# Attention of a language-model tower: the spread of the inverse denominators in two F32R parts, behind the key and value product

## The chip, the cores and the metric

One core of a Trainium2 chip. The metric is the device time of one execution of the whole program in microseconds (us), as the median of repeated runs. One execution is also recorded by the hardware profiler, and the rows below are from it.

## The reference, cut to what matters

A tower of one layer over 16 sequences of 128 tokens, width 512: a token table, attention, and a feed-forward part. The attention, which the change is in, has 16 heads of 32 in 4 groups that share keys and values:

```python
q = (x @ Wq + bq)...; k = (x @ Wk + bk)...; v = (x @ Wv + bv)...
xq = rope(q); xk = rope(k)                     # rounded to bfloat16
qk = einsum('bhtd,bhsd->bhts', xq, xk)
qk = where(causal, qk, -inf)
attn = softmax(qk, axis=-1) * 512 ** (-0.5)
o = einsum('bhts,bhsd->bhtd', attn, xv)
return o @ Wo + bo
```

The softmax's division is done late: the kernel sums the exponentials (the denominators), takes the inverse, and multiplies the value product by it.

## The kernel before

Three phases follow each other: `token_table_phase`, `attention_phase`, `feed_forward_phase`. The attention phase runs 16 steps, one for each sequence n; each engine has its own program, written out by hand, in which it takes its instructions in order and waits on semaphores. Two steps at the start and two at the end are written out, the others are a loop (`pairs`). The work is software-pipelined: in step n, TensorE (PE) does

1. `scores(n)`, then `project_q(n + 1)` (the query product, 12 F32R matmuls of 512 columns);
2. `values(n - 1)`: the denominators by small matmuls with ones into `ps_den[:, 0]` (L981), then the value product into `ps_o` (L986);
3. `spread_inverse(n - 1)` (L993): the inverse denominators `rden`, one row for each head, are spread over the 32 rows of that head by four F32 matmuls with a 0/1 matrix `spread`, into `ps_den`;
4. `project_kv(n + 1)` (L915, 12 F32R matmuls of 256 columns into `ps_x1`);
5. `transpose_max(n)` (L957), `scores_t(n)` (a mask, L938, and the transposed scores, L964), `transpose_x(n + 2)` (L909, into `ps_x1`), `subtract_max(n)` (L970);
6. `output(n - 1, r)`, 12 F32R matmuls of 512 columns (L1000), with `transpose_qk(n + 1)` ahead of the last three.

Around the change these waits matter. VectorE (DVE) takes the reciprocal (`invert`, L800) once the denominators are there (`den_mm`); PE's spread waits for it (`rden_done`). ScalarE (ACT) copies the spread result (`store_scale`, L652); DVE scales the value product with it (`output`, L806); ACT rounds that to F32R (`round_output`, L657), and DVE forms the remainder (`split_output`, L812). On DVE, `store_kv` (L741 and L742, k and v out of `ps_x1`) is queued behind `output`; on ACT, `store_nmt` (L642, the transposed maxima) is queued behind `round_output`. PE's `transpose_x(n + 2)` waits for `kv_out` (L742), and its `subtract_max(n)` for `nmt_out` (L642). DVE's `residual` (L819) waits for the output product, and the next maxima are behind it.

Splitting into F32R parts is used elsewhere in the kernel already: x, its weights, and the output are kept as a high part (rounded to F32R) and a low part (the remainder), and products are summed over the parts.

The first step has no `values`, `spread_inverse` and `output`; the last two have no `transpose_x`; the last has no `project_kv`. After the last step PE does `values(15)`, `spread_inverse(15)` and `output(15)`.

Of the kernel before, what the change touches and what calls it, by code (L numbers as in the profile page):

```python
# [481 lines left out]
def attention_phase(nc, table, ids, wqkv_hi, wqkv_lo, wo_hi, wo_lo, bq, bk, bv, bo, rope_dram, ident, identb,  # L482
# [10 lines left out]
    with ExitStack() as ctx:  # L493
# [24 lines left out]
        nm_s = sb("nm_s", [P, REP, NG, HD], BF16)  # L518
        nm_t = sb("nm_t", [P, REP, T], BF16)
        p = sb("p", [P, NG, REP, T])  # L520
        rden = sb("rden", [P, T])
        scale = sb("scale", [P, REP, T])
        o_f = sb("o_f", [P, REP, T])
        o_hi = sb("o_hi", [P, REP, T], F32R)
# [22 lines left out]
        nmt_mm, nmt_out = sem("nmt_mm"), sem("nmt_out")  # L547
        st_mm, p_done = sem("st_mm"), sem("p_done")
        den_mm, rden_done, spread_mm, scale_done = sem("den_mm"), sem("rden_done"), sem("spread_mm"), sem("scale_done")
        pv_mm, o_done, ohi_done, olo_done = sem("pv_mm"), sem("o_done"), sem("ohi_done"), sem("olo_done")  # L550
        y_mm, bo_done, h_done = sem("y_mm"), sem("bo_done"), sem("h_done")
        h_st, h_agg, h_std_done = sem("h_st"), sem("h_agg"), sem("h_std_done")
# [70 lines left out]
        @block.scalar  # L623
        def _(act):
            def deviations(n0, n1, done):
                act.wait_ge(var_done, done)
                nc.scalar.activation(std1[:, n0:n1], mean1[:, n0:n1, 1], ACT.Sqrt).then_inc(std_done, 1)

            def project_x(n):
                act.wait_ge(xt_mm, n + 1)  # L630
                wait(act, kv_mm, n)
                nc.scalar.copy(x_hi[:], ps_x1[:].rearrange("p (k t) -> p k t", t=T)).then_inc(xhi_done, 1)

            def store_qkt(n):
                act.wait_ge(qkt_mm, n + 1)
                wait(act, st_mm, 2 * n)
                nc.scalar.copy(qk_t[:], x2_bf[:, 0:REP + 1]).then_inc(qkt_out, 1)

            def store_nmt(n):
                act.wait_ge(nmt_mm, n + 1)  # L640
                wait(act, st_mm, 2 * n)
                nc.scalar.copy(nm_t[:], max_bf).then_inc(nmt_out, 1)  # L642

            def exps(n, half):
                act.wait_ge(st_mm, 2 * n + (half + 1))
                wait(act, pv_mm, n)
                nc.scalar.activation(half_of(p, half), half_of(ps_s, half), ACT.Exp).then_inc(p_done, 1)

            def store_scale(n):
                act.wait_ge(spread_mm, n + 1)  # L650
                wait(act, o_done, 2 * n)
                nc.scalar.copy(scale[:], ps_den[:]).then_inc(scale_done, 1)  # L652

            def round_output(n, half):
                act.wait_ge(o_done, n * 2 + (half + 1))
                wait(act, y_mm, n)
                nc.scalar.copy(half_of(o_hi, half), half_of(o_f, half)).then_inc(ohi_done, 1)  # L657

            def norm(n):
                act.wait_ge(xt_mm, n)  # L660
                if isinstance(n, int) and n in (2, 4):
                    act.wait_ge(shift_done, n // 2)
                nc.scalar.activation(xn[:], h[:, n], ACT.Identity, bias=shift1[:, bass.ds(n, 1)],  # L663
                                     scale=rstd1[:, bass.ds(n, 1)]).then_inc(xn_done, 1)

            def step(n, b):
                if isinstance(n, int) and n == 1:
                    deviations(4, NB, 4)
                if has_second(n):
                    norm(n + 2)  # L670
                if not is_first(n):
                    store_scale(n - 1)
                    for half in range(2):
                        round_output(n - 1, half)
                store_nmt(n)
                if has_second(n):
                    project_x(n + 2)
                for half in range(2):
                    exps(n, half)
                if not is_last(n):  # L680
                    store_qkt(n + 1)

            deviations(0, 1, 1)
            project_x(0)
            deviations(1, 2, 2)
            project_x(1)
            deviations(2, 4, 3)
            store_qkt(0)
            pairs(act, NB, step)
            act.wait_ge(h_agg, NB - 1)  # L690
            nc.scalar.activation(h_std[:, 0:NB - 2], h_mean[:, 0:NB - 2, 1], ACT.Sqrt).then_inc(h_std_done, 1)
            store_scale(NB - 1)
            for half in range(2):
                round_output(NB - 1, half)

        @block.vector
        def _(dve):
# [99 lines left out]

            def invert(n):
                dve.wait_ge(den_mm, n + 1)
                nc.vector.reciprocal(rden[:], ps_den[:, 0]).then_inc(rden_done, 1)  # L800

            def output(n, half):
                dve.wait_ge(pv_mm, n + 1)
# [17 lines left out]
            def step(n, b):  # L821
                maxima(n)
                split_max(n)
                if isinstance(n, int) and n < 2:
                    statistics(4 + 8 * n, 8 + 8 * n)
                    if n == 1:
                        add_epsilon(4, NB)
                if not is_last(n):
                    store_q(n + 1)
                if not is_first(n):  # L830
                    invert(n - 1)
                if isinstance(n, int) and n == 1:
                    inverse_deviations(4, NB, 4)
                    shift(4, NB, 4)
                if not is_last(n):
                    rotate_sin(n + 1)
                    rotate_query(n + 1)
                if not is_first(n):
                    for half in range(2):
                        output(n - 1, half)  # L840
                if not is_last(n):
                    store_kv(n + 1, 1 - b)
                if not is_first(n):
                    for half in range(2):
                        split_output(n - 1, half)
                if not is_last(n):
                    turn_key(n + 1)
                    rotate_key(n + 1)
                if is_first(n):
                    statistics(8, 12)  # L850
                if has_second(n):
                    split_x(n + 2)
                second = not isinstance(n, int) or n > 1
                if second:
                    dve.wait_ge(h_done, n - 1)
                    nc.vector.bn_stats(h_stats[:, n - 2], h[:, n - 2]).then_inc(h_st, 1)
                if not is_first(n):
                    residual(n - 1)
# [26 lines left out]
            dve.wait_ge(h_agg, NB - 2)  # L885
            nc.vector.tensor_scalar(h_mean[:, 0:NB - 2, 1], h_mean[:, 0:NB - 2, 1], LN_EPS, None, ALU.add).then_inc(h_agg, 1)
            invert(NB - 1)
            for half in range(2):
                output(NB - 1, half)
            for half in range(2):  # L890
# [10 lines left out]
        def _(pe):  # L901
# [17 lines left out]
            def project_kv(n):  # L919
                pe.wait_ge(xlo_done, n + 1)  # L920
                product(ps_x1[:, 0:2 * KV], D, NQKV, kv_mm)
# [30 lines left out]
            def transpose_max(n):  # L952
                pe.wait_ge(nm_step, n * 4 + 4)
                if not is_last(n):
                    pe.wait_ge(q_out, n + 2)
                for r in range(REP):
                    last = nc.tensor.transpose(max_bf[:, r], nm_s[:, r].rearrange("p g d -> p (g d)"), identb[:])  # L957
                last.then_inc(nmt_mm, 1)
# [31 lines left out]
            def spread_inverse(n):  # L990
                pe.wait_ge(rden_done, n + 1)
                for r in range(REP):
                    last = nc.tensor.matmul(ps_den[:, r], spread[:, r].rearrange("p g d -> p (g d)"), rden[:], start=True, stop=True)  # L993
                last.then_inc(spread_mm, 1)

            def output(n, r):
# [8 lines left out]
            def step(n, b):  # L1005
                scores(n)
                if not is_last(n):
                    project_q(n + 1)
                if not is_first(n):
                    values(n - 1, 1 - b)  # L1010
                    spread_inverse(n - 1)
                if not is_last(n):
                    project_kv(n + 1)
                transpose_max(n)
                scores_t(n)
                if has_second(n):
                    transpose_x(n + 2)
                subtract_max(n)
                for r in range(REP):
                    if r == REP - 1:  # L1020
                        if not is_last(n):
                            transpose_qk(n + 1)
                        pe.wait_ge(p_done, 2 * n + 2)
                    if not is_first(n):
                        output(n - 1, r)
# [3 lines left out]
            project_q(0)  # L1029
            transpose_x(1)  # L1030
            transpose_qk(0)
            pe.wait_ge(consts, 2)
            pairs(pe, NB, step)
            values(NB - 1, (NB - 1) % 2)
            spread_inverse(NB - 1)
# [496 lines left out]
```

## Time and profile before

| | |
|---|---|
| time before, median of 3 runs | 787.52 us (787.04 to 789.56) |
| the profiled execution | 789.2 us, of which 787.4 us are the span from first to last instruction |
| mean granted clock of TensorE | 0.963 |
| busy: PE, DVE, ACT, POOL | 715.9, 511.7, 364.2, 189.5 us |
| spread matmuls (L993) | 128 records, from 194.1 to 396.1 us |

The attention stage lies between about 150 and 403 us of the span. In the rows, an engine's time is busy time; a row of the timeline gives the start, the length, the engine and the line, and in square brackets how long that engine was idle before and who ended it. PEld is PE's weight load, which runs beside its matmuls. POOL is GpSimd. A row with x8 merges eight instructions.

### The profile page before, as it was taken

What the parts mean: (1) busy time and instruction counts of PE and PEld (TensorE: products, weight loads), DVE (VectorE), ACT (ScalarE), POOL (GpSimd) and SP (SyncE); (2) the same over time, 40 slices, a digit from 0 to 9 for tenths busy, and PEclk for the clock granted to TensorE, in tenths of its full rate; (3) what the DMA queues carried; (4) which work ended last, traced back from release to release, by engine and by line L of the source; (5) the groups of instructions that cost most, each with busy time, mean ns of one, the idle gap of its engine ahead of it and who ended that gap; (6) DMA issues with size and microseconds to landing.
All of it is one profiled execution on the core that took longest, in us unless ns stands there. A gap on an engine that the chain in (4) does not pass through costs nothing. (4 is left out here: it accounts for less than half of the span.)

```text
span 787.4 us, 14012 instructions
## 1 busy us (share of the span) xinstructions
PE 715.9 (91%) x4613; PEld 386.5 (49%) x4621; DVE 511.7 (65%) x879; ACT 364.2 (46%) x523; POOL 189.5 (24%) x160
## 2 busy tenths in 40 slices
PE   8999999276999999999769775899999999999997
PEld 4444444154667666666444333344444444444443
DVE  2777678478687787878555777885346552755761
ACT  5676577213535344343434554465127641666320
POOL 4000000551121211111006764244103420244000
PEclk9999999677999999999899996899999999999999
DMA  8577964440000000000001110000010001000011
GB/s 254 185 215 256 249 213 153 144 122 11 1 1 0 0 1 0 0 0 1 1 27 54 53 53 28 0 1 0 13 41 0 0 1 40 15 0 0 0 53 54
DMA packets 25758, 44.11 MB, mean 56 GB/s; under 512 B 5216, under 2 KB 7040, under 8 KB 25728
## 3 DMA queue, kind: packets, MB, share of 16 engines
q1 hardware_dynamic: 24448, 39.52, 16.0%
q0 software_dynamic: 1280, 4.20, 1.8%
q8 instruction: 18, 0.29, 0.2%
q14 instruction: 12, 0.10, 0.0%
HBM read 31.12 MB, written 12.58 MB: 56 GB/s over the span
## 5 line engine op out<-in xcount | busy, mean ns | idle before, releaser
L445 PE MATMUL p_row<-h,act_t 128*128 128x512 f32 x256 | 114.7, 596 | 0.0
L1173 POOL TENSOR_TENSOR wqkv_raw<-wqkv_raw 128x512 f32<-128x512 f32 x56 | 82.2, 1468 | 84.0 <-ACT wqkv_raw L1233 83.1
L1459 PE MATMUL ps_gate<-x_hi,w_gu_t 128*128 128x512 f16 x256 | 98.1, 383 | 3.0 <-ACT wqkv_raw L1228 1.6
L1459 PE MATMUL ps_gate<-x_lo,w_gu_t 128*128 128x512 f16 x256 | 98.0, 383 | 0.0
L1459 PE MATMUL ps_up<-x_hi,w_gu_t 128*128 128x512 f16 x256 | 97.0, 379 | 0.0
L1459 PE MATMUL ps_up<-x_lo,w_gu_t 128*128 128x512 f16 x256 | 97.0, 379 | 0.0
L1321 DVE TENSOR_TENSOR hid<-ps_up,wqkv_raw 128x512 f32 (+1 forms) x64 | 44.2, 691 | 77.5 <-ACT wqkv_raw L1228 38.5
L445 PEld LDWEIGHTS p_row<-h,act_t 128*128 128x128 f32 x256 | 47.1, 191 | 51.0 <-issue 51.0
L1233 ACT ACTIVATE wqkv_raw<-hid 128x512 f32 (+1 forms) x64 | 40.3, 630 | 60.0 <-DVE hid L1321 59.3
L1219 ACT CAST hn_hi<-hn_f 128x512 f32 (+1 forms) x64 | 39.2, 615 | 29.2 <-DVE hn_f L1286 25.2
L652 ACT COPY scale<-ps_den 128x512 f32<-128x512 f32 x16 | 9.4, 587 | 92.7 <-PE ps_den L993 92.7
L610 POOL TENSOR_TENSOR h<-h,bo_bc 128x512 f32 (+1 forms) x16 | 20.6, 1288 | 128.2 <-ACT xn L663 94.0
L915 PE MATMUL ps_x<-wqkv_hi,x_hi 128*128 128x256 f32 (+1 forms) x128 | 48.5, 379 | 1.4 <-DVE x_lo L730 1.4
L1409 PE MATMUL ps_y<-w_proj_t,hn_lo 128*128 128x512 bf16 x128 | 48.5, 379 | 0.3
L1286 DVE TENSOR_TENSOR hn_f<-hid,inv 128x512 f32<-128x512 f32 x64 | 47.0, 745 | 1.0 <-DVE inv L1374 1.0
L1291 DVE TENSOR_TENSOR hn_lo<-hn_f,hn_hi 128x512 f32 (+1 forms) x64 | 44.4, 703 | 3.9 <-ACT hn_hi L1219 3.9
L1409 PE MATMUL ps_y<-w_proj_t,hn_hi 128*128 128x512 bf16 x122 | 46.2, 379 | 0.0
L915 PE MATMUL ps_x<-wqkv_hi,x_lo 128*128 128x256 f32 (+1 forms) x128 | 45.5, 355 | 0.0
L915 PE MATMUL ps_x<-wqkv_lo,x_hi 128*128 128x256 f32 (+1 forms) x128 | 45.3, 354 | 0.0
L1459 PEld LDWEIGHTS ps_gate<-x_hi,w_gu_t 128*128 (+1 forms) x256 | 25.3, 99 | 34.4 <-issue 2.0
L1459 PEld LDWEIGHTS ps_gate<-x_lo,w_gu_t 128*128 (+1 forms) x256 | 25.3, 99 | 30.7 <-issue 2.2
L1459 PEld LDWEIGHTS ps_up<-x_hi,w_gu_t 128*128 (+1 forms) x256 | 25.1, 98 | 30.5 <-DVE hid L1321 0.3
(189 smaller groups left out, 1412.4 us busy)
## 6 DMA issues: line engine op xcount, KB each, us to landing
h<-in_L_ffn_w_gate_up_dram SPq DMA_DIRECT2D x16, 512.0 KB, 7.1
token_table<-h SPq DMA_DIRECT2D x32, 256.0 KB, 3.7
h<-in_L_tok_W_dram SPq DMA_DIRECT2D x7, 1024.0 KB, 8.3
qp_raw<-in_L_ffn_w_proj_dram SPq DMA_DIRECT2D x8, 512.0 KB, 3.7
out_dram<-wo_raw SPq DMA_DIRECT2D x16, 256.0 KB, 2.0
b_bc<-in_L_tok_b_dram SPq DMA_DIRECT2D x8, 256.0 KB, 6.1
h<-in_L_tok_W_dram SPq DMA_DIRECT2D x4, 256.0 KB, 4.0
wqkv_raw<-in_L_attn_Wq_dram SPq DMA_DIRECT2D x1, 1024.0 KB, 7.3
```

Of the source, the lines that this page charges most:

```text
L445: last = nc.tensor.matmul(p_row[:, j % 2], act_t[:, c % 2, m, j * P:(j + 1) * P], w2[:, c % 2, m], start=(m == 0), stop=(m == KD - 1))
L610: nc.gpsimd.tensor_tensor(h[:, n], h[:, n], bo_bc[:], ALU.add).then_inc(bo_done, 1)
L652: nc.scalar.copy(scale[:], ps_den[:]).then_inc(scale_done, 1)
L915: last = nc.tensor.matmul(out, x[:, k], w[:, k, c0:c1], start=(k == 0 and i == 0), stop=(k == KD - 1 and i == 2))
L1173: nc.gpsimd.tensor_tensor(acc, acc, sq[:, b], ALU.add).then_inc(acc_done, 1)
L1219: nc.scalar.copy(hn_hi[:, j], hn_f[:, b]).then_inc(hnhi_done, 1)
L1233: nc.scalar.activation(sq[:, b], hid[:, j], ACT.Square).then_inc(sq_done, 1)
L1286: nc.vector.tensor_tensor(hn_f[:, b], hid[:, j], inv[:], ALU.mult).then_inc(hn_done, 1)
L1291: nc.vector.tensor_tensor(hn_lo[:, j], hn_f[:, b], hn_hi[:, j], ALU.subtract).then_inc(hnlo_done, 1)
L1321: nc.vector.tensor_tensor(hid[:, j], ps_up[:, b], gate[:, b], ALU.mult).then_inc(hid_done, 1)
L1409: last = nc.tensor.matmul(ps_y[:, n % 2], x[:, j, t * T:(t + 1) * T], w_proj_t[:, j], start=(j == 0 and x is hn_hi), stop=(j == JF - 1 and ...
L1459: last = nc.tensor.matmul(bank[:, b], w_gu_t[:, k, bass.ds(col, P)], x[:, m % 2, k], start=(k == 0 and x is x2_hi), stop=(k == KD - 1 and ...
```

## The change

The spread matrix gets a copy in F32R, `spread_r`, made once by ACT. After the reciprocal, DVE forms `rden_hi`, the inverse rounded to F32R, and `rden_lo`, the remainder (`split_inverse`). PE spreads both with F32R matmuls that add up in `ps_den`, eight in place of four F32 ones. On PE, `spread_inverse(n - 1)` stands behind `project_kv(n + 1)` and no longer ahead of it. PE's wait for the constants ahead of the steps is now one for the copy.

```diff
+        spread_r = sb("spread_r", [P, REP, NG * HD], F32R)
         rden = sb("rden", [P, T])
+        rden_hi = sb("rden_hi", [P, T], F32R)
+        rden_lo = sb("rden_lo", [P, T], F32R)
...
             deviations(2, 4, 3)
+            act.wait_ge(consts, 2)
+            nc.scalar.copy(spread_r[:], spread[:].rearrange("p r g d -> p r (g d)")).then_inc(spread_ready, 1)
             store_qkt(0)
...
             def invert(n):
                 dve.wait_ge(den_mm, n + 1)
-                nc.vector.reciprocal(rden[:], ps_den[:, 0]).then_inc(rden_done, 1)
+                nc.vector.reciprocal(rden[:], ps_den[:, 0]).then_inc(rden_step, 1)
+
+            def split_inverse(n):
+                dve.wait_ge(rden_step, 2 * n + 1)
+                wait(dve, spread_mm, n)
+                nc.vector.tensor_copy(rden_hi[:], rden[:]).then_inc(rden_step, 1)
+                dve.wait_ge(rden_step, 2 * n + 2)
+                nc.vector.tensor_tensor(rden_lo[:], rden[:], rden_hi[:].bitcast(F32), ALU.subtract).then_inc(rden_done, 1)
...
                 if not is_first(n):
                     invert(n - 1)
+                    split_inverse(n - 1)
...
             invert(NB - 1)
+            split_inverse(NB - 1)
...
             def spread_inverse(n):
                 pe.wait_ge(rden_done, n + 1)
                 for r in range(REP):
-                    last = nc.tensor.matmul(ps_den[:, r], spread[:, r].rearrange("p g d -> p (g d)"), rden[:], start=True, stop=True)
+                    for part in (rden_hi, rden_lo):
+                        last = nc.tensor.matmul(ps_den[:, r], spread_r[:, r], part[:], start=(part is rden_hi), stop=(part is rden_lo))
                 last.then_inc(spread_mm, 1)
...
                 if not is_first(n):
                     values(n - 1, 1 - b)
-                    spread_inverse(n - 1)
                 if not is_last(n):
                     project_kv(n + 1)
+                if not is_first(n):
+                    spread_inverse(n - 1)
                 transpose_max(n)
...
-            pe.wait_ge(consts, 2)
+            pe.wait_ge(spread_ready, 1)
             pairs(pe, NB, step)
```

## Rows read from the trace of the kernel before

**Rows 1.** The page, its line of busy times, shares and instructions.

```profile
PE 715.9 (91%) x4613; PEld 386.5 (49%) x4621; DVE 511.7 (65%) x879; ACT 364.2 (46%) x523; POOL 189.5 (24%) x160
```

**Rows 2.** Stretches: length, busy PE, PEld, DVE, ACT, POOL, then PEclk, DMA, GB/s.

```profile
303.50:317.00 13.50, 13.28 (x154) 9.24 (x154) 10.63 (x24) 5.64 (x9) 2.46 (x3) 1.00 0.00 0
```

**Rows 3.** Timeline of a middle step: values, reciprocal, spread, next product.

```profile
314.84 1.08 PE L981 MATMUL ps_den<-p,den_ones 128*32 128x128 f32 x32
...
315.74 1.04 PE L986 MATMUL ps_o<-p,v 128*32 128x512 f32 x8
...
315.99 0.96 DVE L800 RECIPROCAL rden<-ps_den 128x128 f32<-128x128 f32 x1
...
317.00 1.16 PE L993 MATMUL ps_den<-rden,spread 128*128 128x128 f32 x8 [0.22 <-DVE rden L800]
...
317.91 0.37 PE L915 MATMUL ps_x<-wqkv_hi,x_hi 128*128 128x256 f32 x1
```

**Rows 4.** Timeline of the same step, the chain behind the spread.

```profile
318.28 0.59 ACT L652 COPY scale<-ps_den 128x512 f32<-128x512 f32 x1 [6.30 <-PE ps_den L993]
...
319.42 0.40 PE L957 MATMUL ps_x<-identb,nm_s 128*128 128x128 bf16 x4
...
319.94 0.28 DVE L742 TENSOR_TENSOR v<-ps_x,bqkv 128x128 f32<-128x128 f32 x1
...
320.17 0.58 ACT L642 COPY nm_t<-ps_x 128x512 bf16<-128x512 bf16 x1
...
320.44 0.66 PE L909 MATMUL ps_x<-ident,xn 128*128 128x128 f32 x4
...
321.03 0.40 PE L970 MATMUL ps_s<-nm_t,ones 32*128 32x512 bf16 x4
```

**Rows 5.** Timeline, end of that step and the next one's denominators.

```profile
324.90 0.69 DVE L819 TENSOR_TENSOR h<-ps_den,h 128x512 f32 x1 [1.86 <-PE ps_den L1000]
...
328.37 1.08 PE L981 MATMUL ps_den<-p,den_ones 128*32 128x128 f32 x32
```

**Rows 6.** Timeline, two successive F32R weight loads at the head of the output.

```profile
321.35 0.19 PEld L1000 LDWEIGHTS ps_den<-wo_hi,o_hi 128*128 128x128 f32 x1 [0.23 <-issue]
...
321.46 0.19 PEld L1000 LDWEIGHTS ps_den<-wo_hi,o_lo 128*128 128x128 f32 x1
```

**Rows 7.** Timeline, two small dependent instructions of VectorE.

```profile
314.29 0.21 DVE L790 CAST nm_s<-negmax 128x16 bf16<-128x16 f32 x1
...
314.54 0.18 DVE L792 TENSOR_TENSOR nm_rest<-negmax,nm_s 128x16 f32<-128x16 f32 x1
```

**Rows 8.** Timeline, step n = 14, which transposes no further x.

```profile
374.73 0.39 PE L970 MATMUL ps_s<-nm_t,ones 32*128 32x512 bf16 x4
...
374.10 0.58 ACT L642 COPY nm_t<-ps_x 128x512 bf16<-128x512 bf16 x1
```

**Rows 9.** Timeline, step n = 15 and the last output behind it.

```profile
383.32 1.42 PE L993 MATMUL ps_den<-rden,spread 128*128 128x128 f32 x8 [2.06 <-DVE rden L800]
...
387.18 0.61 PE L970 MATMUL ps_s<-nm_t,ones 32*128 32x512 bf16 x4 [0.89 <-ACT nm_t L642]
...
398.48 0.50 PE L1000 MATMUL ps_den<-wo_hi,o_hi 128*128 128x512 f32 x1 [2.09 <-DVE o_lo L812]
...
386.55 0.58 ACT L642 COPY nm_t<-ps_x 128x512 bf16<-128x512 bf16 x1
```

**Rows 10.** Timeline, the spread of step n = 1.

```profile
194.08 1.16 PE L993 MATMUL ps_den<-rden,spread 128*128 128x128 f32 x8 [1.35 <-DVE rden L800]
```

**Rows 11.** Timeline, GpSimd's spread matrix and ScalarE's first store of q and k.

```profile
151.90 0.72 POOL L599 TENSOR_SCALAR_AFFINE_SELECT spread<-spread 128x512 f32<-128x512 f32 x1
...
167.68 0.69 ACT L637 COPY qk_t<-ps_x 128x640 bf16<-128x640 bf16 x1 [2.91 <-PE ps_x L931]
```

**Rows 12.** Stretches with little PE work, columns as in rows 2.

```profile
384.00:386.00 2.00, 2.00 (x29) 1.09 (x27) 0.56 (x2) 0.68 (x2) 0.00 (x0) 0.52 0.03 8
...
396.00:398.00 2.00, 0.39 (x4) 0.20 (x2) 0.76 (x3) 1.03 (x3) 0.00 (x0) 1.00 0.00 0
```

More of the change, by code:

```diff
@@ L549, in attention_phase @@
         den_mm, rden_done, spread_mm, scale_done = sem("den_mm"), sem("rden_done"), sem("spread_mm"), sem("scale_done")
+        rden_step, spread_ready = sem("rden_step"), sem("spread_ready")
         pv_mm, o_done, ohi_done, olo_done = sem("pv_mm"), sem("o_done"), sem("ohi_done"), sem("olo_done")
```

## The prediction

> **What bounds the kernel now.** I read the page first: TensorE (PE) is busy 715.9 us of 787.4 [rows 1]. The change touches only the attention stage, so next came the table by stretches: in one attention step of 13.5 us PE is busy 13.28 us at a granted clock of 1.00 [rows 2]. That says PE bounds the stage, but not whether it does so by its own work or by a chain that happens to fit under it; only the timeline of one step tells that. The denominators' products of two successive steps start at 314.84 and 328.37, so a step lasts 13.53 us [rows 3, 5]. Inside it PE waits in one place that the profile names: the spread starts at 317.00, when VectorE's (DVE) reciprocal (315.99 + 0.96 = 316.95) is done, 0.22 us after the modelled end of the value product [rows 3]. Everywhere else PE seems full. But what the spread releases should be followed too. It is: its copy by ScalarE (ACT) at 318.28, then the scaling of the output by DVE, then on DVE the copy of v, ending 319.94 + 0.28 = 320.22, and on ACT the copy of the maxima, ending 320.17 + 0.58 = 320.75. PE's transposes of the next x need the copied v (they overwrite its PSUM bank) and start at 320.44; the subtraction of the maxima needs the copied maxima and starts at 321.03 [rows 4]. So this chain stands only 0.22 and 0.28 us ahead of PE. A wait that was really met ends sooner: at the 16th step PE starts 387.18, 0.05 us after the maxima are copied (386.55 + 0.58), as it starts 0.05 us after the reciprocal [rows 3, 9]. The chain's slack is therefore about 0.17 to 0.23 us, and I take 0.2. The spread is the head of a chain that almost sets the step, and this change moves that head.
>
> **Part 1, the order on PE.** The spread goes behind the key and value product. First its new start. The value product starts at 315.74 and lasts 1.04 us as modelled; each record is 0.59 us, of which 1.04 - 0.59 = 0.45 is what one of its two waves occupies, so the array is free near 315.74 + 2 x 0.45 = 316.64 [rows 3]. The key and value product takes from 317.91 to the next group at 319.42, so 1.51 us [rows 3, 4]. It would start at about 316.7 and the spread at 318.2, against 317.00: **1.2 us later** (1.1 if nothing lies between the groups). What PE gains is the hole, 0.3 us; what the chain loses is 1.2 us. Until the copy of v and of the maxima PE has only the transposes of the maxima, the mask and the first scores, as before, so it then stands. The transposes of x can start 0.05 us after v, at 320.22 + 1.2 + 0.05 = 321.5 against 320.44, about 1.0 later; what follows takes PE's own time, as now. The DVE and ACT work behind it moves along: DVE waits 1.86 us for PE before its residual today [rows 5], so the residual and the maxima stay PE's.
> So each of the 12 steps n = 2 to 13 grows by 1.2 - 0.2 = 1.0 us: **12.0 us**. At n = 14 no x is left to transpose, and the maxima's copy ends 374.10 + 0.58 = 374.68 with PE starting at 374.73, no slack at all [rows 8]: **1.2 us**.
>
> **Part 2, the split of the inverse.** DVE gets two 128x128 instructions. The like one takes 0.28 us (the copy of v [rows 4]), and a dependent one starts 0.04 us behind its predecessor (314.29 + 0.21 to 314.54 [rows 7]): 2 x 0.28 + 2 x 0.04 = 0.64 us. From 316.95 that gives 317.59, 0.6 us before the spread's turn at 318.2, so in the 13 steps above it costs nothing; if the product in front were gone, it would cost 0.64 - 0.3 and more. Behind it on DVE are queued the rotation of the query, then the output; the rotation slides 0.64, the output waits for the scale, which comes 1.2 later, so nobody sees it.
> It shows where DVE is late or no product stands between. At n = 1 the spread starts at 194.08 after a wait of 1.35 us for the reciprocal [rows 10]: the product now lies in that wait, the spread starts 0.64 later, less the slack of 0.2: **0.45 us**. At n = 15 there is no next product; PE waited 2.06 us for the reciprocal, then 0.89 for the maxima [rows 9]: **0.64 us**. After the last step PE waited 2.09 us for the split output, at the end of the same chain [rows 9]: **0.64 us**.
>
> **Part 3, the matmuls of the spread.** Four F32 matmuls leave, each of which the profile shows as two records; eight F32R ones of 128 columns come. Before, the spread took 317.91 - 317.00 = 0.91 us, eight records of 0.11 [rows 3]. No F32R matmul under 256 columns is in the trace. What bounds it from below is the weight load: two successive F32R weight loads stand 0.11 us apart when the second has nothing else to wait for (321.35 and 321.46) [rows 6]. Eight of them are 0.88 us, so I take the length **unchanged**. Bounds: with no limit but the columns, half of the key and value product's 1.51/12 = 0.126 us each, 0.50 in all, 0.4 less; and if 128 columns of F32R cost what an F32 matmul costs (two records, 0.22), 1.8 us, 0.9 more. Either acts on all 16 spreads, as they head the chain.
> The Trainium skill ("TensorE: Matmul & The Clock Gate", "Back-to-back issue gap") has pairs of load and matmul at 128 columns follow every 81 ns or so. By that figure, as an estimate, the spread would take 0.65 us and the whole would come 16 x 0.24 = 3.8 us lower; I rest on the load spacing.
>
> **Part 4, the constant.** ACT rounds the spread matrix once, about 0.59 us like its other 512-wide copies [rows 4], ahead of the first store of q and k, before which it stands idle for 2.91 us [rows 11]; the matrix itself was made at 151.90 + 0.72. PE waits for the copy at a place that is behind this. Nothing; if that cover were gone, 0.6 us once.
>
> **Sum.** 12.0 + 1.2 + 0.45 + 0.64 + 0.64 = 14.9 us. The profiled execution took 789.2 us (787.4 of span and 1.8 around it), so 804.1 by its measure; the median before is 787.5, 1.7 lower, and on it the forecast is 787.5 + 14.9 = **802.4 us**.
>
> **Rivals.**
> *Short F32R matmuls cost what F32 ones do* (the change doesn't lighten the spread but doubles it). Against it: the load spacing. For it: no row of that shape. Price 16 x 0.9 = 14.4: 817 us. Chance 0.18.
> *The spread is halved.* The columns alone count, 16 x 0.4 = 6.4 us back: 796 us. For it: an F32R matmul of 512 or 256 columns follows the next at the columns' pace. Chance 0.10. The Trainium skill ("FP8 and Floating Point Precision", "TensorE Precision Notes") counts four passes for true FP32, which eight reduced ones would halve; the trace agrees for the F32 part, as four matmuls take 0.91 us.
> *The granted clock falls in the new stall.* PE would stand some 1.2 us in every step. At n = 15, after the wait of 2.06 us, the clock was 0.52 from 384 to 386; but at 396 to 398 PE was busy only 0.39 of 2 us and had 1.00 [rows 9, 12]. At the half clock the spread took 1.42 instead of 1.16 us [rows 3, 9], and I estimate some 2 us for such a step in which half the work runs so: 12 x 2.3 = 28, 830 us. Chance 0.05.
> *Faster: the chain has more slack than I read.* Its place is the wait of the transposes for v. If that slack were over 1.2 us instead of 0.2, PE's own sum would count: the hole of 0.3 and the halved spread of 0.4, 14 x 0.7 = 10 us less, 778 us. It would decide from a slack of 0.9 or so; against it stand the 0.22 and 0.28 us of rows 4. Chance 0.04.
> *About the same:* this slack partly there, 788 us, chance 0.03.
>
> **How the numbers follow.** My forecast has 0.60. With 0.10 below and 0.18 above it the range must reach both neighbours: 795 to 818 leaves out about 0.12. Its own range is 799 to 806 (new start 1.1 to 1.3 later, slack 0.15 to 0.25). A change of 0.3%, 2.4 us, is about what a measurement of this kernel can tell. Slower: 0.60 + 0.18 + 0.10 + 0.05 = 0.93; same 0.03; faster 0.04.
>
> **What would show it.** Step length 14.5 us instead of 13.53. No wait before the spread for n = 2 to 14, with DVE's remainder done 0.6 us before it; a new wait of about 1.1 us before the transposes of x, ended by the copy of v; the maxima's copy 1.2 us later after the value product. Spread records 0.11 us apart (0.06 or 0.22 for the rivals). Clock 1.00 through the steps. If the transposes start without a wait, the theory of the chain is wrong.

## The result and the profile after

The changed kernel takes 805.7 us (802.96 to 807.65, 4 runs) against 787.6 us before (787.04 to 789.56): a ratio of 1.022 with a 95% interval of 1.018 to 1.026, 18.1 us slower. Its four runs differ by the clock granted to TensorE (PE): 0.956 on the mean in the two above 807 us, 0.963 and 0.960 in those at 803.0 and 804.2. The profiled one is at 807.65, with a span of 805.9.

The page of the changed kernel, its line of busy times [rows 1]:

```profile
PE 718.4 (89%) x4613; PEld 386.9 (48%) x4621; DVE 517.4 (64%) x911; ACT 364.7 (45%) x524; POOL 189.6 (24%) x160
```

PE has 2.5 us more work as modelled in a span that is 18.5 longer, and VectorE (DVE) 5.7, so PE's own added work is not what the time went into; whether DVE's is, the timeline has to tell. One middle step, timeline of the changed kernel (start, length, engine, line; L996 and L1001 are the value products, L806 the reciprocal, L811 and L813 the split, L1009 the spread; it answers to [rows 3, 4, 5]):

```profile
294.80 1.08 PE L996 MATMUL ps_den<-p,den_ones 128*32 128x128 f32 x32
...
295.69 1.04 PE L1001 MATMUL ps_o<-p,v 128*32 128x512 f32 x8
...
295.94 0.96 DVE L806 RECIPROCAL rden<-ps_den 128x128 f32<-128x128 f32 x1
296.94 0.32 DVE L811 CAST rden_hi<-rden 128x128 fp32r<-128x128 f32 x1
297.29 0.29 DVE L813 TENSOR_TENSOR rden_lo<-rden,rden_hi 128x128 fp32r<-128x128 f32 x1
...
298.15 0.22 PE L1009 MATMUL ps_den<-rden_hi,spread_r 128*128 128x128 f32 x1
298.15 0.19 PEld L1009 LDWEIGHTS ps_den<-rden_lo,spread_r 128*128 128x128 f32 x1
...
298.26 0.19 PEld L1009 LDWEIGHTS ps_den<-rden_hi,spread_r 128*128 128x128 f32 x1
...
298.99 0.40 PE L972 MATMUL ps_x<-identb,nm_s 128*128 128x128 bf16 x4
299.27 0.59 ACT L656 COPY scale<-ps_den 128x512 f32<-128x512 f32 x1 [7.32 <-PE ps_den L1009]
...
300.91 0.28 DVE L748 TENSOR_TENSOR v<-ps_x,bqkv 128x128 f32<-128x128 f32 x1
...
301.14 0.58 ACT L646 COPY nm_t<-ps_x 128x512 bf16<-128x512 bf16 x1
...
301.34 0.63 PE L924 MATMUL ps_x<-ident,xn 128*128 128x128 f32 x4 [1.26 <-DVE v L748]
...
301.90 0.39 PE L985 MATMUL ps_s<-nm_t,ones 32*128 32x512 bf16 x4
...
305.78 0.69 DVE L832 TENSOR_TENSOR h<-ps_den,h 128x512 f32 x1 [1.84 <-PE ps_den L1016]
```

Counted from the denominators' product, the spread starts at 3.35 us where it started at 2.16, with no wait, and the split is done 0.57 us before it (297.29 + 0.29). The copy of v ends at 6.39 instead of 5.38, that of the maxima at 6.92 instead of 5.91, and PE, which had no wait there, now stands 1.26 us for it. The transposes of x start at 6.54 instead of 5.60. The wait is there in all of the 12 steps, in turn 1.18 and 1.26 us, and once more at n = 1 with 1.09 (the longest in the row below, 3.4 us, is that of the first step, which was there before). The waits of the changed kernel (engine and line, what it waited for, us in all, times, longest):

```profile
PE ps_x L924 <- DVE v L748: 19.1, 14, 3.4
...
PE ps_den L1009 <- DVE rden_lo L813: 4.7, 3, 2.7
```

Where the 18.5 us of span lie, from the starts of the same instructions in both traces. The kernel before:

```profile
186.48 2.29 DVE L782 TENSOR_REDUCE negmax<-ps_s 128x16 f32<-128x2048 f32 x1 [2.31 <-PE ps_s L948]
...
206.65 1.08 PE L981 MATMUL ps_den<-p,den_ones 128*32 128x128 f32 x32
...
368.97 1.08 PE L981 MATMUL ps_den<-p,den_ones 128*32 128x128 f32 x32
...
393.08 1.08 PE L981 MATMUL ps_den<-p,den_ones 128*32 128x128 f32 x32 [0.87 <-DVE h L819]
...
404.24 0.86 PE L1397 MATMUL ps_sum<-ident,wo_raw 128*128 128x128 f32 x4 [2.72 <-DVE wo_raw L1272]
```

The changed kernel:

```profile
208.37 1.08 PE L996 MATMUL ps_den<-p,den_ones 128*32 128x128 f32 x32
...
381.19 1.08 PE L996 MATMUL ps_den<-p,den_ones 128*32 128x128 f32 x32
...
392.60 1.08 PE L996 MATMUL ps_den<-p,den_ones 128*32 128x128 f32 x32 [0.18 <-DVE h L832]
...
406.91 1.08 PE L996 MATMUL ps_den<-p,den_ones 128*32 128x128 f32 x32 [0.88 <-DVE h L832]
...
421.06 0.66 PE L1414 MATMUL ps_sum<-ident,wo_raw 128*128 128x128 f32 x4 [2.73 <-DVE wo_raw L1289]
```

Each number is a difference of two such starts (the first row is a start, the last what is left of the span); all are us.

| stretch | before | after | more | forecast |
|---|---|---|---|---|
| to the maxima of n = 1 (DVE) | 186.48 | 187.54 | 1.06 | 0 |
| from there to the denominators in n = 2 | 20.17 | 20.83 | 0.66 | 0.45 |
| 12 steps to those in n = 14 | 162.32 | 172.82 | 10.50 | 12.0 |
| to those in n = 15 | 10.35 | 11.41 | 1.06 | 1.2 |
| to the last ones | 13.76 | 14.31 | 0.55 | 0.64 |
| to the first transposes of the feed-forward | 11.16 | 14.15 | 2.99 | 0.64 |
| to the end | 383.16 | 384.84 | 1.68 | 0 |

The last stretch of the attention is the one that stands out. Stretches of the changed kernel (columns as in [rows 2]), behind the last spread:

```profile
412.00:414.00 2.00, 1.16 (x3) 0.97 (x4) 1.69 (x5) 0.66 (x2) 0.00 (x0) 0.50 0.00 0
414.00:416.00 2.00, 2.00 (x7) 1.52 (x5) 0.00 (x0) 0.00 (x0) 0.00 (x0) 0.50 0.00 0
416.00:418.00 2.00, 2.00 (x6) 1.32 (x4) 0.00 (x0) 0.00 (x0) 0.00 (x0) 0.50 0.00 0
```

The output products there ran at the half level, 1.2 GHz; from 208 to 396 us, over the twelve steps, the granted clock was 1.00 throughout. In the kernel before, PE waited as long ahead of the last output products (2.09 us) and the clock was 1.00 [rows 9, 12]. At n = 15 it fell in both kernels.

### The profile page after: what moved, and what is told of

It is laid out like the page before. It is cut to its first block and busy times, and to the rows that moved or that the text cites. A ratio compares the mean times of both kernels' runs of the same rounds, so it can differ in the third digit from the quotient of the medians.

```text
span 805.9 us, 14060 instructions
## 1 busy us (share of the span) xinstructions
PE 718.4 (89%) x4613; PEld 386.9 (48%) x4621; DVE 517.4 (64%) x911; ACT 364.7 (45%) x524; POOL 189.6 (24%) x160
## 5 line engine op out<-in xcount | busy, mean ns | idle before, releaser
L1245 ACT ACTIVATE wqkv_raw<-ps_gate 128x512 f32<-128x512 f32 x64 | 37.9, 593 | 5.4 <-PE ps_gate L1476 5.2
```

The costliest lines, as they stand in the source:

```text
L1245: nc.scalar.activation(gate[:, b], ps_gate[:, b], ACT.Silu).then_inc(silu_done, 1)
```

## The experiments

The theory of the chain: the spread heads a chain over ScalarE (ACT) and DVE to the copies of v and of the maxima, and moving it later moves them. The rival of the work: what was added (two DVE instructions, eight F32R matmuls) costs, and the order only fills PE's hole. The rival of the clock: the new stall lowers the granted clock. The kernel before was timed again beside the experiments: 789.15 us in the median of 13 runs beside the order, the split, the freed copies and the split done twice, and 787.55 us of 23 runs beside the others. Each ratio is to the one beside it; a difference of times to the changed kernel (805.7 us) goes over two series and is good to a microsecond or two. The traces are of one execution each.

### One part alone: the order

```diff
                     values(n - 1, 1 - b)
-                    spread_inverse(n - 1)
                 if not is_last(n):
                     project_kv(n + 1)
+                if not is_first(n):
+                    spread_inverse(n - 1)
```

> The kernel before with one part of the change alone: the spread stands behind the key and value product, still as four F32 matmuls of the unsplit inverse. Chain theory (the spread heads a chain through ACT and DVE to the copies of v and of the maxima, with 0.2 us of slack): the step grows from 13.53 to about 14.45 us, PE waits 1.2 us for the copy of v before its transposes of x; n = 1, n = 15 and the end pay nothing, as there is no split: about 12.5 us more than before, 800 us. Rival, work theory (the added DVE and F32R work costs, the new order only fills PE's hole of 0.3 us): 14 x 0.3 = 4 us less than before, 783 us.

Measured: 801.8 us (797.69 to 805.14), ratio 1.015 (1.010 to 1.020) to before. A middle step lasts 14.48 us. Its timeline:

```profile
291.26 1.08 PE L981 MATMUL ps_den<-p,den_ones 128*32 128x128 f32 x32
...
294.62 1.05 PE L993 MATMUL ps_den<-rden,spread 128*128 128x128 f32 x8
...
297.88 0.63 PE L909 MATMUL ps_x<-ident,xn 128*128 128x128 f32 x4 [1.30 <-DVE v L742]
```

The order by itself makes the whole of the longer step, with the same wait for the copy of v (1.30 us). Its twelve steps make 11.4 us more than before. With the split on top the step is 0.08 shorter (14.40); of that, 0.05 goes with the spread itself, as the eight F32R matmuls take 0.84 us up to the next group where the F32 ones take 0.89 in this place.

### The other part alone: the split

```diff
                 if not is_first(n):
                     values(n - 1, 1 - b)
+                    spread_inverse(n - 1)
                 if not is_last(n):
                     project_kv(n + 1)
-                if not is_first(n):
-                    spread_inverse(n - 1)
```

(against the changed kernel)

> The changed kernel with the old order on PE: the inverse is split in two F32R parts, and the spread stands right behind the value product. Chain theory: the spread starts 0.65 us later than before and is 0.07 shorter, less 0.2 of slack: 0.4 us in each of the 12 loop-like steps (13.9 us a step), 0.6 us at n = 1, 14, 15 and at the end, together some 7 us more than before, 794 us. Work theory: nearly all of the loss is here, 800 us or more.

Measured: 804.1 us (802.9 to 804.41), ratio 1.017 (1.015 to 1.020) to before. The total is the one that the rival of the work gave (800 or more), and not the 794 of the chain. A middle step lasts 14.14 us, 0.62 more than before, and not the 0.4 that was expected:

```profile
281.09 1.08 PE L996 MATMUL ps_den<-p,den_ones 128*32 128x128 f32 x32
...
283.85 0.33 PE L1009 MATMUL ps_den<-rden_hi,spread_r 128*128 128x128 f32 x1 [0.82 <-DVE rden_lo L813]
...
287.23 0.66 PE L924 MATMUL ps_x<-ident,xn 128*128 128x128 f32 x4
```

PE waits 0.82 us for the low part instead of 0.22, so the two DVE instructions lie bare. My subtraction of the slack was wrong: here PE's own work behind the spread (the key and value product) starts later together with the chain, so the distance between the two stays, and PE loses the whole delay. The slack counts only where PE's work is pulled ahead of the spread. Twelve steps of 0.62 make 7.4 of the 15.2 us by which its span is longer; of the rest, 3.0 lie at n = 1, 1.7 at n = 14 and 15, and 1.9 behind the last denominators. At n = 1 PE waited 2.78 us for the low part, and the stretch behind it was at the half clock:

```profile
197.00:199.00 2.00, 2.00 (x11) 2.00 (x11) 1.17 (x4) 0.59 (x1) 0.00 (x0) 0.50 0.00 0
```

From the denominators in n = 1 to those in n = 2 it took 18.91 us against 15.87. How much of the 3.0 us is the clock's and how much the split's was not separated. So either part loses by itself, and the added work does cost where nothing covers it. Together they lose less than their sum (the ratios are 1.015, 1.017 and 1.022), as the product covers the split.

### The late spread with the two copies freed

```diff
@@ vector, step (against the changed kernel)
+                if not is_last(n):
+                    store_kv(n + 1, 1 - b)
                 if not is_first(n):
                     for half in range(2):
                         output(n - 1, half)
-                if not is_last(n):
-                    store_kv(n + 1, 1 - b)
@@ scalar, step
                     store_scale(n - 1)
+                store_nmt(n)
+                if not is_first(n):
                     for half in range(2):
                         round_output(n - 1, half)
-                store_nmt(n)
```

> The changed kernel (late spread, split) with two queues reordered: DVE copies k and v ahead of scaling the output, ACT copies the maxima ahead of rounding the output. The late spread then no longer holds back the two copies. Chain theory: the wait before the transposes of x goes; what is late next is the output product, which waits for the low part of the output; a step of about 13.6 us against 14.40, the whole some 13 us faster than the changed kernel, 790 to 792 us. Work or clock theory (the late copies don't matter): no change against the changed kernel, 803 to 807 us.

Measured: 790.8 us (787.84 to 793.4, 10 runs), ratio 1.001 (0.998 to 1.004) to before, a step of 13.58 us. Nothing was taken out of the changed kernel: the same matmuls, the same split, the same late spread, and 15 us are gone, 9.8 of them in the twelve steps.

```profile
288.27 1.08 PE L997 MATMUL ps_den<-p,den_ones 128*32 128x128 f32 x32
...
293.49 0.66 PE L925 MATMUL ps_x<-ident,xn 128*128 128x128 f32 x4
...
294.08 0.40 PE L986 MATMUL ps_s<-nm_t,ones 32*128 32x512 bf16 x4
...
294.90 0.50 PE L1017 MATMUL ps_den<-wo_hi,o_hi 128*128 128x512 f32 x1 [0.42 <-DVE o_lo L826]
...
301.89 1.08 PE L997 MATMUL ps_den<-p,den_ones 128*32 128x128 f32 x32
```

The wait before the transposes is gone, and what is late next is the output product, by 0.42 us, for the low part of the output, as expected. This settles the chain against the work for the order as it is in the changed kernel.

### The two queue moves without the late spread

The same two moves in the kernel before.

> The kernel before with the two queue moves alone (DVE copies k and v ahead of scaling the output, ACT copies the maxima ahead of rounding it), the spread in its old place. Chain theory: with the early spread the copy of v cannot come before the key and value product ends (0.1 us before the present start), and the scaled output now stands behind it: the low part comes 0.6 us later, which is inside the 0.8 us that the output product has to spare: no change, 13.5 us a step, 788 us. Rival (the queue moves by themselves are worth the 13 us that they gave the changed kernel): 775 us.

Measured: 790.5 us (787.08 to 792.43, 10 runs), ratio 1.001 (0.999 to 1.004); a step of 13.57 us against 13.53. The moves are worth nothing where the spread is early; the 15 us above are what the late spread costs with the two copies queued behind it.

### The split done twice

```diff
             def split_inverse(n):
-                dve.wait_ge(rden_step, 2 * n + 1)
                 wait(dve, spread_mm, n)
-                nc.vector.tensor_copy(rden_hi[:], rden[:]).then_inc(rden_step, 1)
-                dve.wait_ge(rden_step, 2 * n + 2)
-                nc.vector.tensor_tensor(rden_lo[:], rden[:], rden_hi[:].bitcast(F32), ALU.subtract).then_inc(rden_done, 1)
+                for i in range(2):
+                    dve.wait_ge(rden_step, 4 * n + 2 * i + 1)
+                    nc.vector.tensor_copy(rden_hi[:], rden[:]).then_inc(rden_step, 1)
+                    dve.wait_ge(rden_step, 4 * n + 2 * i + 2)
+                    nc.vector.tensor_tensor(rden_lo[:], rden[:], rden_hi[:].bitcast(F32), ALU.subtract).then_inc(rden_step if i == 0 else rden_done, 1)
```

> The changed kernel with the two DVE instructions of the split done twice, 0.65 us more of them for each inverse. Chain theory: in the steps with a key and value product in front they had 0.57 us to spare, so a step grows by 0.1 us at most (14.5); n = 1, n = 15 and the end pay 0.65 each: 3 us over the changed kernel. Work theory: 0.65 us each of 16 times, 10 us over it.

Measured: 816.4 us (814.27 to 818.88), ratio 1.034 (1.030 to 1.038) to before, 10.6 us more than the changed kernel. The total is the one that the rival of the work gave, but not for its reason: nine of the twelve steps last 14.52 to 14.68 us, 0.1 to 0.3 more than 14.40, near the 0.1 of the chain and far from the 0.65 of the rival; one takes 14.96, and two take 16.06. In the step of 14.96 the clock was 1.00, but one of DVE's roundings took 0.55 us where it takes 0.23 to 0.35 in the others of the twelve, and PE stood for the low part:

```profile
236.78 0.55 DVE L812 CAST rden_hi<-rden 128x128 fp32r<-128x128 f32 x1
...
238.29 0.33 PE L1010 MATMUL ps_den<-rden_hi,spread_r 128*128 128x128 f32 x1 [0.23 <-DVE rden_lo L814]
```

One of the two of 16.06 us, stretches and timeline:

```profile
284.00:286.00 2.00, 0.81 (x8) 0.56 (x4) 1.93 (x7) 1.22 (x3) 0.00 (x0) 0.89 0.00 0
286.00:288.00 2.00, 2.00 (x9) 1.15 (x8) 1.71 (x6) 1.67 (x3) 0.00 (x0) 0.50 0.00 0
```

```profile
285.37 0.93 PE L925 MATMUL ps_x<-ident,xn 128*128 128x128 f32 x4 [1.19 <-DVE v L748]
```

Around the wait of 1.19 us before the transposes the granted clock fell to the half level, and the step cost 1.5 us more; so it was in the other step of 16.06 us, and in none of the rest. Behind the twelve steps, n = 14 and 15 took 3.7 us more than in the changed kernel, again with stretches at the half level (392 to 394 and 402 to 408 us), and the end 0.65 more. The clock is a second price of the stall: it falls in some steps and not in others with the same wait.

### Unread products in the waits

```diff
+            def fill():
+                pe.wait_ge(kv_out, NB)
+                for _ in range(2):
+                    for k in range(KD):
+                        nc.tensor.matmul(ps_x1[:], x_hi[:, k], wqkv_hi[:, k, 0:D], start=True, stop=True)
...
                     values(n - 1, 1 - b)
+                if is_last(n):
+                    fill()
...
             spread_inverse(NB - 1)
+            fill()
```

(against the changed kernel)

> The changed kernel with eight products whose result nobody reads put into two waits of PE: after the value product of the last step (PE waits 2.65 us there) and after the last spread (2.09 us). Each lot takes 1.9 us, so it fits. Clock theory: the granted clock stays at 1.00 behind both; that saves about 2 us behind the first (398 to 405 us was at the half clock) and up to 2 us behind the second in those runs in which it fell: a median of 802 us against 805.7, and runs closer together. If the half clock there is not what the runs above 807 us have in common: no change or up to 1 us slower.

Measured: 802.8 us (801.58 to 806.32), ratio to before 1.019 (1.014 to 1.023). Stretches of its profile, at n = 15 and behind the last spread:

```profile
400.00:402.00 2.00, 2.00 (x5) 1.61 (x6) 0.00 (x0) 1.98 (x3) 0.00 (x0) 0.50 0.00 0
...
412.00:414.00 2.00, 2.00 (x9) 1.31 (x7) 0.00 (x0) 0.00 (x0) 0.00 (x0) 1.00 0.00 0
```

Behind the last spread the clock stayed at 1.00, and the stretch from the last denominators to the feed-forward took 11.69 us against 14.15: **2.5 us** of the changed kernel's profiled time went with the half clock there. At n = 15 it fell all the same, in the later wait for the maxima, and once more at n = 14 (12.95 us against 11.41). By its median the expectation holds, though the ratios with and without the filling (1.019 and 1.022) lie within each other's intervals; by its spread it does not: 4.7 us between its runs, as many as without. That the filling itself held the clock is likely and not shown by this run alone: behind the last spread the clock held with the filling in this profile and in that of the last run below, but without it too in two of eight (the kernel before and the order alone).

### A version with a part of the product ahead

From these runs: what the order gains is PE's hole of 0.3 us, and three of the twelve key and value matmuls fill that. The remaining nine stay behind the spread, and the inverse stays unsplit.

```diff
@@ tensor, step (against the kernel before; product and project_kv take the range of k)
                     values(n - 1, 1 - b)
+                if not is_last(n):
+                    project_kv(n + 1, range(0, 1))
+                if not is_first(n):
                     spread_inverse(n - 1)
                 if not is_last(n):
-                    project_kv(n + 1)
+                    project_kv(n + 1, range(1, KD))
@@ vector, step
-                    for half in range(2):
-                        output(n - 1, half)
+                    output(n - 1, 0)
                 if not is_last(n):
                     store_kv(n + 1, 1 - b)
+                if not is_first(n):
+                    output(n - 1, 1)
@@ scalar, step
                     store_scale(n - 1)
-                    for half in range(2):
-                        round_output(n - 1, half)
+                    round_output(n - 1, 0)
                 store_nmt(n)
+                if not is_first(n):
+                    round_output(n - 1, 1)
```

> The kernel before (unsplit F32 inverse) with three of the twelve key and value matmuls, not all, ahead of the spread, which just fill PE's hole of 0.3 us; DVE copies k and v between the two halves of the scaled output, ACT copies the maxima between the two halves of the rounding. Chain theory: the spread starts 0.1 us later than before, the chain to the copy of v is shortened by 0.4 us, PE has no stall left: a step of 13.2 to 13.3 us, some 3 to 4 us less than before in all, 784 us. Rival (the chain through the output's low part or the copy of v sets the end all the same): a step of 13.5, no change.

Measured: 784.5 us (781.25 to 789.12, 12 runs), ratio 0.994 (0.992 to 0.997) to before, a small gain but clear of the noise. Every middle step lasts 13.22 us:

```profile
296.99 1.08 PE L984 MATMUL ps_den<-p,den_ones 128*32 128x128 f32 x32
...
297.89 1.04 PE L989 MATMUL ps_o<-p,v 128*32 128x512 f32 x8
...
298.86 0.38 PE L917 MATMUL ps_x<-wqkv_hi,x_hi 128*128 128x256 f32 x1
...
299.32 1.05 PE L996 MATMUL ps_den<-rden,spread 128*128 128x128 f32 x8
...
302.27 0.66 PE L911 MATMUL ps_x<-ident,xn 128*128 128x128 f32 x4
...
310.21 1.08 PE L984 MATMUL ps_den<-p,den_ones 128*32 128x128 f32 x32
```

PE has no wait left in the step. The spread is at 2.33 us after the denominators (296.99 to 299.32), 0.17 later than before, and the copies come in time. Whether they would have come in time without being moved between the two halves was not tried.

### The same with the two waits filled

The unread products of above in this kernel. Without them it has this stretch at n = 15:

```profile
382.00:384.00 2.00, 2.00 (x6) 1.61 (x5) 0.00 (x0) 1.98 (x3) 0.00 (x0) 0.50 0.00 0
```

> The kernel of the run before this one, with the eight unread products in the same two waits of PE (2.06 and 2.09 us in the kernel before). Clock theory: the clock doesn't fall at n = 15, where it was at the half from 384 to 391 us: 2 us less again, 782 us. Otherwise no change against it.

Measured: 781.7 us (780.2 to 782.85, 6 runs), ratio 0.991 (0.987 to 0.994), the fastest of all: ten of the twelve runs without the filling, taken beside them, are slower than all six. From the denominators in n = 15 to the last ones it took 11.55 us against 13.77 without the filling, from there to the feed-forward 11.15 against 12.69, and the clock stayed at the full level of 2.4 GHz:

```profile
382.00:384.00 2.00, 1.43 (x7) 0.72 (x5) 0.53 (x1) 1.69 (x2) 0.00 (x0) 1.00 0.00 0
```

## Why the prediction was right, and which of its terms were off

**The mechanism.** As forecast, the order moved the head of the chain. Spread 1.19 us later (forecast 1.2); hole filled; a wait for the copy of v of 1.18 to 1.26 (forecast 1.1); step 14.40 (forecast 14.5). Each of these is shown by the trace, and the freed copies show that the late copies, and not the work, hold the time.

**The 12 steps** came at 0.875 us each instead of 1.0, 10.5 instead of 12.0. Two sizes were wrong, and their errors partly cancel. First, the copy of v came only 1.01 later (6.39 against 5.38) and not 1.2 like the spread, mostly because ScalarE's copy of the spread starts 1.12 us after the spread does (299.27 and 298.15) where it started 1.28 us after it (318.28 and 317.00). Second, the slack was 0.07 (0.22 - 0.15) and not 0.2: the 0.05 us between a release and PE's start, which I took from two other waits, is 0.15 at this one (the copy of v ends at 301.19, the transposes start at 301.34). So the transposes came 0.94 later (6.54 against 5.60), about as said, the subtraction of the maxima 0.91 (7.10 against 6.19), and the next denominators 0.875.

**The split** was hidden where I said, with 0.57 us to spare (forecast 0.6). Its bare places cost 0.66 at n = 1 (forecast 0.45; the rounding took 0.59 us there, 0.23 to 0.32 in later steps), 0.55 at n = 15 (forecast 0.64) and 0.53 at the end, where the clock held (11.69 us with the filled wait against 11.16 before; forecast 0.64). What I wrote of a bare split, "0.64 - 0.3 and more", was too little: it cost 0.62 a step where it was tried, for the slack does not help against a delay that PE shares.

**The F32R matmuls.** Their weight loads stand 0.11 us apart in the spread (298.15 and 298.26), so the bound from two loads of the output product was the right row, and both rivals, the halved and the doubled spread, fell. The figure of 81 ns of the Trainium skill ("TensorE: Matmul & The Clock Gate", "Back-to-back issue gap") is not reached: 0.84 us for eight is 105 ns each. The Trainium skill ("FP8 and Floating Point Precision", "TensorE Precision Notes") counts four passes for a true FP32 product. An estimate from that count alone would halve the spread, and the trace does not bear it out: four F32 matmuls took 0.91 us, eight F32R ones 0.84.

**The step that missed** is the end: 0.64 us forecast, 2.99 measured in the profiled run. I had the clock as a rival for all 12 steps, at 28 us (2.3 a step) and a chance of 0.05, where it never fell in the changed kernel's profile; in two steps of the split done twice it did, at 1.5 us each. For one fall at the end I had no term, and 2.5 of the 2.99 are that: with the wait filled the clock held and they were gone. The fall is not the change's alone. Behind the same wait of 2.09 us it came too in the profiles of the split alone, the freed copies, the split done twice, and of two kernels with the early unsplit spread, the queue moves alone and the part ahead (this stretch is 12.49 and 12.69 us there, against 11.16 before).

**How much of the total is luck.** What the trace gives to the change by its own mechanism is 0.66 + 10.5 + 1.06 + 0.55 + 0.53 = 13.3 us, 1.6 less than the 14.9 forecast. The other 5.2 of the 18.5 us of span (1.06 ahead of the maxima of n = 1, 2.5 of clock at the end, 1.68 in the feed-forward) were in no term. The forecast of 802.4 us is 3.3 below the median; the two runs with the higher mean clock (803.0 and 804.2) are 0.6 and 1.8 above it. The direction, the path and the size of the steps are the mechanism's; that the total came as near as it did is in part luck, as terms too large stood in for others that were missing.

**Not settled.** 1.06 us arise before the maxima of n = 1. They are hardly the change's: the changed kernel, the split alone, the filled waits and the split done twice have the same instructions up to the first denominators, and in their profiles those start at 191.36, 191.42, 188.87 and 188.09 us (190.78 before). Such executions differ by up to 3.3 us before the first denominators, not much less than the 4.7 us between the runs of the changed kernel. The 1.68 us of the feed-forward lie beside a granted clock of 0.83 in its first 20 us, against 0.91 before; this was not tried. What decides whether the clock falls in a given wait stays open as well.

## What to carry to other kernels

A small step whose result three other engines hand on is the head of a chain: before moving work in front of it, follow the chain to the instruction of the bottleneck engine that waits for its end, and count how far it is ahead of that. Move ahead only as much as the hole holds (three matmuls of twelve, with the copies moved forward, 3 us gained; all twelve, 12.7 lost, and 18 with the split), and look in the other engines' queues for what stands behind the chain without needing it. A term that delays the chain and the bottleneck engine alike gets no credit from the slack between them. Read a slack from the very wait in question: the delay from a release to PE's start was 0.05 us at one wait and 0.15 at another.

## What the runs showed of the hardware

The granted clock of TensorE fell to the half level in waits of 1.2 us (two of twelve steps with the split done twice, 1.5 us each) and held in waits of 2.1 us elsewhere [rows 12]. Behind one and the same wait of 2.1 us, ahead of the last output products, it fell in six of eight profiles without filling. F32R matmuls of 128 columns follow each other every 0.11 us, like most of the 256-column ones (0.11 to 0.12 us), so that a spread in two F32R parts takes nearly as long as one in F32 (0.84 us against 0.89 in the same place).
